# Convolution stage: A section loads issued by ScalarE, v loads in half as many transfers of twice the size

### Which function is being tuned?

```python
x = x + conv(_ln_c(x))          # u * y @ Wo + bo, with:
#   u = silu(x @ Wu + bu); v = silu(x @ Wv + bv)
#   a = MLP of the 27x27 relative positions * 0.999 ** distance
#   y[b, i, j, c] = sum over (i', j') of a[i - i', j - j', c] * v[b, i', j', c]
t = _to_tokens(x)
t = t + ffn(_ln_t(t))           # Haar transform, 512 -> 2048 -> 256, gelu, inverse
```

### What was edited?

ScalarE now issues the four A loads: in its chunk n, once y is free, it waits for T of chunk n and then loads the A of chunk n+2, ahead of the four copies of chunk n. SyncE keeps the y stores and the v loads. The v loads of a slot are no longer both image halves (kh) of 11 images, 14 transfers of 77 KB or 70 KB, but one kh of 22 (or 21) images, 7 transfers; the slots stay six in eight chunks, and the bytes and the 512-byte pieces stay the same. The first v buffer is filled by the same transfers as before. The clears of v on GpSimd follow the new pieces. ScalarE's last 16 chunks are unrolled as well.

```diff
-MORE_PIECES = (0, 11, 22, 33, 44, 54, IMAGES)
+MORE_PIECES = (0, 22, 43, IMAGES)
...
-def load_v(q, env, j, s, piece, bounds=MORE_PIECES):
-
-    b0, b1 = bounds[piece:piece + 2]
-    for kh in range(2):
-        for p in range(ROWS_HALF):
-            row = (kh * ROWS_HALF + p) * SIDE
-            src = env.v_dram.rearrange("(b q) c -> q b c", q=POS)[row:row + SIDE, b0:b1, bass.ds((2 * j + s) * VC, VC)]
-            q.dma_start(env.v[s][p * PAD:p * PAD + SIDE, kh, b0:b1, :], src).then_inc(env.v_loaded[s], 16)
+def load_v(q, env, j, s, kh, b0, b1):
+
+    for p in range(ROWS_HALF):
+        row = (kh * ROWS_HALF + p) * SIDE
+        src = env.v_dram.rearrange("(b q) c -> q b c", q=POS)[row:row + SIDE, b0:b1, bass.ds((2 * j + s) * VC, VC)]
+        q.dma_start(env.v[s][p * PAD:p * PAD + SIDE, kh, b0:b1, :], src).then_inc(env.v_loaded[s], 16)
...
+    PIECES = [(kh, b0, b1) for b0, b1 in zip(MORE_PIECES[:-1], MORE_PIECES[1:]) for kh in range(2)]
...
             def chunk(j, s, tt, first, last):
                 n = 2 * TPV * j + TPV * s + tt
-                if not (first and n < 2):
-                    sp.wait_ge(T_ready, n - 1)
-                    load_A(sp, env, n, tt % 2)
                 if not (first and n < 2):
                     sp.wait_ge(y_out, BANKS * (n - 1))
                     store_y(n - 2, tt % 2)
...
-                        load_v(sp, env, j, 1, tt - 1)
+                        load_v(sp, env, j, 1, *PIECES[tt - 1])
                     elif not last:
-                        load_v(sp, env, j + 1, 0, tt - 1)
+                        load_v(sp, env, j + 1, 0, *PIECES[tt - 1])
...
         @block.scalar
         def _(act):
-            def chunk(j, s, tt, first):
+            def chunk(j, s, tt, first, last):
                 n = 2 * TPV * j + TPV * s + tt
                 par = tt % 2
                 if not (first and n < 2):
                     act.wait_ge(y_stored[par], 32 * (TPV * j + TPV // 2 * s + tt // 2))
+                if not (last and s == 1 and tt >= TPV - 2):
+                    act.wait_ge(T_ready, n + 1)
+                    load_A(act, env, n + 2, par)
                 for qq in range(BANKS):
                     act.wait_ge(bank_ready, BANKS * n + qq + 1)
```

More of the change, by code:

```diff
@@ L420, in first_v @@
                     sp.wait_ge(v_stored[s], 16 * pairs_of(piece))
-                load_v(sp, env, 0, 0, piece, FIRST_PIECES)
+                for kh in range(2):
+                    load_v(sp, env, 0, 0, kh, *FIRST_PIECES[piece:piece + 2])
             b = d["L0_conv_bv"]
@@ L670, in convolve @@
     BLOCKS = 4
-    PIECE_LOADS = 2 * ROWS_HALF * 16
+    PIECE_LOADS = ROWS_HALF * 16
+    FIRST_LOADS = 2 * (len(FIRST_PIECES) - 1)
+    PIECES = [(kh, b0, b1) for b0, b1 in zip(MORE_PIECES[:-1], MORE_PIECES[1:]) for kh in range(2)]
     with ExitStack() as ctx:
@@ L685, in _ @@
         def _(pool):
-            for piece in range(V_PIECES):
-                b0, b1 = MORE_PIECES[piece:piece + 2]
-                nc.gpsimd.memset(v1[0:VP, :, b0:b1, :], 0.0).then_inc(v1_cleared, 1)
+            for kh, b0, b1 in PIECES:
+                nc.gpsimd.memset(v1[0:VP, kh, b0:b1, :], 0.0).then_inc(v1_cleared, 1)
         @block.sync
@@ L756, in chunk @@
                 if tt == 0:
-                    early = 0 if s else len(FIRST_PIECES) - 1 - V_PIECES
+                    early = 0 if s else FIRST_LOADS - V_PIECES
                     pe.wait_ge(v_loaded[s], PIECE_LOADS * (V_PIECES * (j + 1) + early))
@@ L795, in _ @@
                 for tt in range(TPV):
-                    chunk(0, s, tt, True)
-            with act.Fori(1, VCH // 2) as j:
+                    chunk(0, s, tt, True, False)
+            with act.Fori(1, VCH // 2 - 1) as j:
                 for s in range(2):
                     for tt in range(TPV):
-                        chunk(j, s, tt, False)
+                        chunk(j, s, tt, False, False)
+            for s in range(2):
+                for tt in range(TPV):
+                    chunk(VCH // 2 - 1, s, tt, False, True)
 def groups(nc, d, env):
```

### Where does the old version spend its time?

The page is one execution under the profiler, slowest core; times in us unless marked ns, Lnnn a source line. Parts: engine busy times, 40 slices in busy tenths (PEclk is TensorE's granted clock), DMA queues, the critical chain, the costliest instruction groups (busy, mean ns, idle before and its releaser), DMA issues.

```text
span 3294.7 us, 51262 instructions
## 1 busy us (share of the span) xinstructions
PE 2896.4 (88%) x17050; PEld 2447.8 (74%) x17050; DVE 1948.8 (59%) x3798; ACT 1012.0 (31%) x1901; POOL 346.1 (11%) x303
## 2 busy tenths in 40 slices
PE   8899999997655565667999999999999999999998
PEld 6678778786544444556788888888888888888888
DVE  3465565554453444455766676666676666766664
ACT  5233333332111111113243333343333433333433
POOL 2021010112000000000111111111111111111111
PEclk9999999998777777778999999999999999999997
DMA  3444645556887767786311212112212112122110
GB/s 121 160 156 174 180 181 171 193 187 146 166 168 158 157 155 156 158 168 191 107 65 65 99 67 86 67 64 75 91 64 89 64 64 99 67 81 72 64 63 22
DMA packets 299118, 385.13 MB, mean 117 GB/s; under 512 B 25474, under 2 KB 195202, under 8 KB 298251
## 3 DMA queue, kind: packets, MB, share of 16 engines
q1 hardware_dynamic: 270794, 306.75, 35.1%
q10 hardware_dynamic: 28224, 77.08, 6.1%
HBM read 221.20 MB, written 162.53 MB: 116 GB/s over the span
## 4 chain that ended last, share of the span: by engine, by line
PE 38%; DVE 10%; issue 3%; POOL 1%; ACT 1%; DMA 1%; DVEq 0%; ACTq 0%; POOLq 0%
PE work L977 19%; PE acc L977 10%; PE ffn L977 9%; DVE zh L1214 3%; DVE u L1211 2%; DVE s L1160 2%; DVE r L1156 2%; POOL s L946 1%; DVE zl L1216 1%; ACT u L1098 1%; PE ffn L1002 0%; DMA x<-w_scratch 0%; DVE r L1162 0%; DMA x<-in_L_conv_Wo 0%; DMA x<-in_fc_wT 0%
## 5 line engine op out<-in xcount | busy, mean ns | idle before, releaser
L740 DVE STREAM_TRANSPOSE T<-A 128x672 f32<-128x672 f32 x448 | 347.3, 842 | 384.9 <-DMA A<-rel_kernel 343.1
L1098 ACT ACTIVATE u<-work,bu 128x512 f32<-128x512 f32 (+1 forms) x200 | 136.1, 681 | 840.2 <-PE work L977 837.4
L768 PE MATMUL psB<-T,v_chunk 112*64 112x196 f32 x2048 | 233.4, 400 | 161.1 <-DVE T L740 156.7
L1246 DVE TENSOR_TENSOR hl<-hf,hh 128x256 fp32r<-128x256 f32 (+1 forms) x400 | 168.2, 421 | 326.1 <-ACT hh L1118 326.1
L768 PEld LDWEIGHTS psB<-T,v_chunk 112*64 112x64 f32 x2048 | 195.0, 201 | 199.5 <-issue 138.6
L768 PE MATMUL psB<-T,vB 112*64 112x196 f32 x2048 | 220.4, 384 | 125.3 <-DVE T L740 125.3
L977 PE MATMUL work<-xth,wu_hi 128*128 128x512 f32 (+1 forms) x800 | 313.2, 391 | 13.1 <-DVE xtl L1143 13.1
L977 PE MATMUL acc<-wo_hi,zh 128*128 128x512 f32 x784 | 314.4, 401 | 10.5 <-DVE zl L1216 10.4
L570 PE MATMUL psVA<-wv_hi,xthA 128*128 128x512 f32 x784 | 321.7, 410 | 0.0
L570 PE MATMUL psVA<-wv_lo,xthA 128*128 128x512 f32 x784 | 313.2, 400 | 0.0
L570 PE MATMUL psVA<-wv_hi,xtlA 128*128 128x512 f32 x784 | 313.1, 399 | 0.0
(11 more groups left out here) (133 smaller groups left out, 5701.7 us busy)
## 6 DMA issues: line engine op xcount, KB each, us to landing
v_scratch<-vA ACTq DMA_DIRECT2D x98, 512.0 KB, 2.6
y_scratch<-yB SPq DMA_DIRECT2D x128, 392.0 KB, 5.0
y<-y_scratch SPq DMA_DIRECT2D x192, 256.0 KB, 5.1
xA<-in_x SPq DMA_DIRECT2D x98, 256.0 KB, 2.7
xt_scratch<-xtA ACTq DMA_DIRECT2D x98, 256.0 KB, 2.0
xt<-xt_scratch SPq DMA_DIRECT2D x24, 1024.0 KB, 7.0
x<-in_x SPq DMA_DIRECT2D x24, 1024.0 KB, 5.0
out<-r SPq DMA_DIRECT2D x24, 1024.0 KB, 5.0
```

Source lines behind the costliest of these rows:

```text
L740: tr = nc.vector.transpose(turned[:, :, jj], windows)
L768: mm = nc.tensor.matmul(bank[h * IMAGES:(h + 1) * IMAGES, (q % 2) * POS:(q % 2 + 1) * POS], v[s][0:VP, kh, :, tt * CC + c], T[par][0:VP, c ...
L1098: nc.scalar.activation(u[:, m % 2, 0:n], work[m % 2][:, 0:n], ACT.Silu, bias=bu[:, m:m + 1]).then_inc(u_ready, 1)
L1246: nc.vector.tensor_tensor(hl[:, m % HR, 0:pairs], hf[:, m % 2, 0:pairs], hh[:, m % HR, 0:pairs].bitcast(F32), ALU.subtract).then_inc(hl_re ...
```

### What were the times without the change?

| what | value |
|---|---|
| time before, median of 3 runs | 3294.27 us (3288.43 to 3297.01) |
| the profiled execution | 3296.5 us, span 3294.7 us |
| TensorE busy | 2896.4 us (88%), 74% for weight loads |
| VectorE busy | 1948.8 us (59%) |
| ScalarE busy | 1012.0 us (31%) |
| queue 1 (SyncE) | 270794 packets, 306.75 MB, 35.1% of 16 engines |
| queue 10 (ScalarE) | 28224 packets, 77.08 MB, 6.1% |
| first and last transpose of the convolution (L740) | 800.1 and 1520.5 us |

### What happened to the run time?

Faster: a run takes 5.2% less time than it did.

The kernel takes 3125.11 us (median of four runs, 3120.13 to 3127.44) against 3295.64 us measured beside it. The ratio is 0.9481, with a 95% interval of 0.9457 to 0.9505: 170 us less, where the forecast was 74 us less and the range ended at 3172 us. The profiled execution took 3120.13 us, its span is 3118.3 us.

What follows compares the result with a forecast made beforehand. SyncE's issue order was taken as the bound, then the transfers: 1.6 us over about 45 loop chunks is 72 us, the unrolled ends 5 us at most; 3294 less 74 is 3220 us, range 3172 to 3266 us.

Steps and rivals of the forecast that it cites:

- SyncE's order of issue sets the pace: Convolution loop before: SyncE's issuing of A, y and v loads bounds it, and VectorE idles 7.42 us waiting for A.
- 13.2 us from one A load to the next: Loop slot with v loads before: 1.84 us issuing A, 1.42 us y stores, 9.16 us 14 v loads, rest waits and gaps.
- seven large v loads 6 to 7 us of issuing: SyncE in the loop after: 4.6 us at the old 0.65 us each, but larger loads may well take 6 to 7 us.
- 154 GB/s goes to some 178 GB/s: Loop transfer rate after the change, taking 11.9 us a chunk to 10.3 us.
- the transfers become the new bound: Convolution stage after: transfers expected to bound it, since the bytes stay; short stretches had reached 195 GB/s at 85% busy.
- its own better case: Convolution: if the transfers hold 195 GB/s, the time is nearer 3175 us.
- about 45 chunks at 11.9 us: Convolution loop: 1.6 us saved on each of about 45 chunks, 72 us in all.
- 119 MB at 164: Convolution stage before: about 119 MB moved in 725 us, 164 GB/s.
- give 5 us at most: Unrolled ends of the convolution: already at 10 us a chunk (35 transposes in 50 us), so 5 us gain at most.
- no longer waits for A: Loop after: VectorE and TensorE, 5.4 to 7 us a chunk, no longer wait for A.
- the issuing fits in ScalarE's idle time: ScalarE in the convolution: its 1.84 us of issuing A fits in its idle time.
- The fear that didn't come true: Loop: y stores land later behind larger v loads, delaying A; 0.3 us more a chunk, about 3313 us; chance of slower 0.04.

### Why was the prediction wrong in its size?

The forecast was 3220 us, 74 us less than before; 3125 us were measured, 170 us less. The bound of before was named rightly. Two terms of the sum failed: the rate that the transfers reach in the loop, and the gain of the unrolled ends.

**Right: what bounds the stage before.** The prediction said that SyncE's order of issue sets the pace of the convolution. The cause of the gain is that SyncE's serial issuing was the bound and was relieved twice: its issues and register instructions took 304 of the 392 us of the loop before, and as they fell or rose from kernel to kernel, the loop did by nearly as much (58 us less of them made it 67 us shorter, 66 us more made it 56 us longer). With the A loads alone moved to ScalarE the kernel took 3174 us, 117 us less, against 64 times 1.84 us of issuing, 118 us. With the v loads alone made half as many it took 3210 us, 81 us less. With the A loads on ScalarE and the v loads left at fourteen a slot, but four tiny loads a chunk put on SyncE instead, it took 3275 us: about 100 of the 117 us went again. The Trainium skill states in "DMA: Bandwidth & Descriptors", section "Issuing engines are not separate DMA queues", that starting transfers from several engines saves only the time in which the sequencer issues them. The tiny loads agree that it is this time that was saved. The same page of the Trainium skill calls it usually small beside the transfer. Here the issuing of the four loads took 1.84 us in a chunk of 12.6 us, on the path, where one of them landed 2.9 us after its issue by the median.

The prediction gave 13.2 us from one A load to the next in a slot with v loads. It is 13.04 us, from the load at 1108.73 us to this one:

```profile
1121.77 1.84 SPq L651 DMA_DIRECT2D A<-rel_kernel  x4
```

It gave seven large v loads 6 to 7 us of issuing, and not the 4.6 us that their number alone would ask. They took 5.7 us a slot in the loop (136 us for 24 slots), where fourteen small ones had taken 7.1 us.

**The first step that failed: "154 GB/s goes to some 178 GB/s".** That the transfers become the new bound was right in direction, and its rate was too low. The stage runs at 209 GB/s with the DMA engines 96% busy, and the loop at 215 GB/s. The prediction gives no working for 178, which lies between the rate of before and the best short stretch, 195 GB/s; its own better case, 195 GB/s and 3175 us, was too low as well. The loop was also taken as about 45 chunks at 11.9 us; it is 32 chunks at 12.6 us, and the rest is unrolled. In the loop the gain was 3.6 us a chunk and not 1.6, 111 us and not 72. That bytes count after the change was shown by loading only half of v in the slots: 21.8 MB less, 88 us less.

Would the rate divided by the DMA share have given the ceiling? 154 GB/s at 72% is 214 GB/s, and by 214 GB/s the loop comes to 282 us, where 280.9 us were measured. But this fit owes something to the choice of the stretch: 195 at 85% is 229, 164 at 80% is 205, the whole stage of before, 158 at 78%, is 203, and this stretch of before gives 181:

```profile
900.00:1000.00 100.00, 56.85 (x544) 48.80 (x540) 43.38 (x56) 17.03 (x35) 0.00 (x0) 0.79 0.91 165
```

All of them lie above 178. (The stage of before moved 115 MB at 158 GB/s, and not 119 MB at 164.)

**The second step that failed: the unrolled ends "give 5 us at most".** They gave 66 us, 36.1 at the start and 29.6 at the end, so 61 us of the miss lie there and 39 us in the loop. The prediction took them as fast already, at 10 us a chunk from one stretch of 50 us; over the whole start it was 11.3 us (158.5 us for 14 chunks), over the end 9.1 us (164.2 us for 18). SyncE issued the A and v loads in the same order there (no v loads in the last eight chunks). A high DMA share did not mean that nothing was left to win: over the unrolled start the engines were 93% busy before, at 172 GB/s, and after the change it ran at 220 GB/s.

**The third: VectorE "no longer waits for A".** It still stood 194.1 us idle before A, after 343.1 us. A lands later than before, 5.4 us after its issue by the median, where it had been 2.9 us. That goes with the large v loads: with A on ScalarE and fourteen small v loads a slot it was 3.6 us, with the engines 93% busy, and with A on SyncE and seven large v loads 5.3 us, at 92%. It didn't hurt the sum, which was made from bytes.

**Left out: how much hangs on where ScalarE issues A.** The prediction said only that the issuing fits in ScalarE's idle time. With the same loads behind the four copies the kernel took 3240 us, 115 us more. So two thirds of the gain need A ahead of the copies.

**The fear that didn't come true.** The y stores do land later, 6.9 us after their issue and not 5.0, and ScalarE waits for them before it issues A. Whatever it cost, the issues taken away gave more.

**What stays open.** It is not fully known what bounds the stage after. Full DMA engines (96%), slow issues that become fast again with fewer bytes, and the half loads speak for the transfers. But four tiny loads a chunk on SyncE cost 56 us, though their 0.5 MB at 215 GB/s are only 2 us; SyncE's time and the engines' time for small pieces aren't told apart. SyncE's issues and register instructions still take 213 of the 281 us of the loop after, as each v load holds it longer than before. Nor is it tested why the two halves of the change, 117 and 81 us alone, give 170 us together and not 198. TensorE's granted clock in the stage rose from 0.78 to 0.87, and its busy time for the same matmuls fell from 453 to 417 us. Two chunks of the timeline of before, one after 11.14 us of idle TensorE and one after 0.71 us:

```profile
1104.95 8.32 PE L768 MATMUL psB<-T,vB 112*64 112x196 f32 x64 [11.14 <-DVE T L740]
```

```profile
819.46 5.59 PE L768 MATMUL psB<-T,v_chunk 112*64 112x196 f32 x64 [0.71 <-DVE T L740]
```

The same 64 matmuls took 8.32 us and 5.59 us. That fewer waits of TensorE shortened the path in this way too is argued, not tested.

### What carries over to other kernels?

When a stage waits for loads while the DMA engines aren't full, add up the issuing time of the engine that issues them, over every slot and every kind of transfer, and compare it with the length of the stage; take transfers from it by moving a group to an engine that waits, or by making them fewer and larger. Then test it: tiny loads in the place of the moved ones show whether it was the issuing time. For the ceiling that comes next, don't use the rate that an issue-bound stretch reached. The rate of a stretch divided by its DMA share gave 181 to 229 GB/s here, where 215 GB/s were measured in the loop after: a rough mark, better taken over the whole stage than from one short stretch. Count the chunks of each part of a stage, loop and unrolled ends, from the trace. Put moved issues ahead of the new engine's work on the same chunk, not behind it.

### What was not expected of the hardware?

- Tiny loads cost as much to issue as large ones: four loads of 2 KB took 1.83 us of SyncE, four of 74.5 KB took 1.84 us, 0.46 us each. A v load took 0.32 us at least, whether of 77 KB or of twice that; the median was 0.32 and 0.40 us before, and 0.62 and 0.71 us when the engines were full (for the two buffers).
- A DMA share of 0.9 doesn't show that the transfers are the bound: it was 0.93 at 190 GB/s with A alone moved, 0.92 at 182 GB/s with the v loads alone changed, 0.91 at 184 GB/s with A behind the copies, and the whole change still moved 215 GB/s.
- Nor does a share near 1.0 stand for one rate: the loop showed 215 GB/s at 100% with the whole change and 191 GB/s at 99% with 0.5 MB of 64-byte pieces added in the stage.
- The median time from the issue of A to its landing nearly doubled, from 2.9 to 5.4 us, on a queue that held nothing but A in this stage. With A on the same queue and the small v loads on SyncE's it was 3.6 us.
